# One merged last step in a fused attention and expert kernel, image rows sent earlier, and expert products taken half by half

## The chip, the cores and the metric

The kernel runs on one core of a Trainium2 chip. The metric is the device time of one execution in microseconds (us), as the median of the runs shown. The core's engines are TensorE (PE; its weight loads are listed apart as PEld), VectorE (DVE), ScalarE (ACT), GpSimd (POOL) and SyncE (SP), each with a queue that runs in program order. They wait for one another by semaphores. PE writes into eight banks of PSUM, which DVE and ACT read and so set free. Bulk data moves by DMA queues that SP fills; scattered rows move by indirect DMAs that POOL issues.

## The reference

32 images become 16 tokens each and are joined with 128 text tokens to sequences of 144 tokens by 192 features. Then follow one attention layer and one layer of experts, each behind a layer norm and added to its input.

```
h = tokenizer(x)                       # 32 x 16 x 192: shifted copies, norm over 3840 values, product
h = concatenate([h, txt], axis=1)      # 32 x 144 x 192
h = h + attention(layernorm(h))        # 12 heads of 64, causal, output product W_O
h = h + experts(layernorm(h))          # 8 experts, top 2, hidden width 768, exact gelu
# experts: logits -> top 2 -> softmax of the two; pos = running count of earlier
# tokens of the same expert; a token at pos >= 864 is dropped by that expert
```

The running count goes over all tokens in order, so an image token's place in its expert's table depends on the counts of all sequences ahead of it.

## The kernel before

**Set-up.** The first 90 us or so compute the image tokens and split the weights into a high and a low half-precision part. Nearly every product is a sum of such parts (`TERMS`, five matmuls for a contraction over 192 features).

**Attention.** The work is cut into 18 pairs (`NPAIR`). Pairs 0 and 1 hold the 512 image tokens (4 groups of 128), pairs 2 to 17 hold two sequences' text tokens each. The pairs run through a software pipeline of 24 steps, s = -1 to 22. In a step, a helper `f(off, n)` works on pair s - off and does nothing if there is no such pair. So in step s PE computes the projections of pair s (`item(0, 0..9)`, L679 and L685), the scores of pair s-1 (`scores`, L717 and L724), their transposes and products with V (`transpose_p` L736 to L740, `pv` L758 to L765), the last products of pair s-2, its transposed attention and the output product (`transpose_a` L783, `merge` L794), and the router and the counts of pair s-3 (`transpose_r` L808, `router` L818, `count` L830 to L836). The order of each engine's step is written out by hand in `step_pe`, `step_dve`, `step_act`, `step_pool` and `step_sp`. DVE takes the row maxima (L900), the copies out of PSUM (L910, L928, L938), the residual (L1002) and many small operations for the router and the slots; ACT the exponentials (L1364) and casts; POOL the low halves (L1520 to L1568), the square roots (`inv_h`, L1552) and the sends. In steps 18 to 22 fewer and fewer of the helpers have a pair left: step 18 still computes scores(1, 0..3) of pair 17, step 19 merges it, step 20 routes it.

**The banks that matter.** `po` takes the transposed attention, the merge, the router and the counts of three pairs in turn; `pj` (two) the projections, `sps` (two) the scores, `ptp` (two) the transposed weights, `ops` the products with V.

**Expert table.** A text row goes to its slot in the table `xg_d` as soon as its pair is counted (`send`, L1576, four sends a pair). Image rows need the counts of the sequences ahead. DVE computes their slots in `place_images` (L1311 to L1326), for groups 0 to 2 at the end of step 18 and for group 3 after the last step; POOL sends them (`send_image`, L1329, two sends a group), six in step 19 and two after the last step:

```
            if s == NPAIR:
                place_images(v, ch, 0, 3)
```

In `step_pool`, the six sends stand behind `inv_h(2)`, the square root of the pair before the previous one, and ahead of the next step's `low_r(3)` (L1568), the low halves that PE's router transposes need.

**Experts.** SP reads an expert's 864 rows from `xg_d` (L1704, L1705) once all sends have landed; PE transposes them (L1720), two blocks of 128 rows at a time. The experts are pipelined too: a step t computes 12 first products `q` of expert t (L1732; 128 hidden units times 432 rows, five matmuls), the gelu on ACT (L1761, L1766) and its low half on DVE (L1815), and, between them, the seven blocks `u` of expert t-1's second product (L1743, L1747; 19 matmuls, 128 rows times 192 features), as a table says:

```
        F2AT = {0: 0, 2: 1, 4: 2, 6: 3, 8: 4, 9: 5, 11: 6}
...
                    m, hf = divmod(q, 2)
...
                if two and q in F2AT:
                    u, tt, pr = F2AT[q], t - 1, 1 - par
                    if u == 0:
                        wait(pe, "hld", NQ * (tt + 1))
```

`hf` is the half of the rows, `m` the 128 hidden units: products 0 and 1 are the two halves of the same hidden units. A block of the second product takes all six `m` for 128 rows, so block 0 waits for all 12 (`hld`). The two banks of the second product (`po` and a `ptp`) alternate by `u`. DVE scales a block by its tokens' weights into `y` (`second`, L1804), and POOL adds it to the output in memory (L1837), expert t-1's first add after all adds of the expert before it. The transposes of expert t+1's rows follow products 7 to 10 (`PREP0`); DVE also splits weights (`w1_lo`, L596) after the subtractions of products 5 and 6. A first step (t = 0) has no second product, a last one (t = 8) no first product.

## Time and profile before

| what | value |
|---|---|
| median of 3 runs | 845.35 us (844.38 to 846.76) |
| the profiled execution | 847.61 us, span 845.7 us |
| busy share of the span | PE 87%, PEld 72%, DVE 76%, ACT 70%, POOL 61% |
| mean granted clock of PE | 0.945 |
| last pair's last row maxima end | 578.81 us |
| last pair's residual starts | 603.52 us |
| PE gets the first expert's rows | 638.54 us |
| second expert step starts, last of the first products ends | 659.46 us, 820.11 us |
| last add to the output ends | 840.68 us |

The span is the time between the first and the last instruction of the profiled execution; what its own time has beyond it, 1.9 us, lies around the program. Instants are counted from the span's start. A timeline row gives start, duration, engine, line, operation, output and inputs, and in brackets the engine's idle time ahead of it with the instruction or transfer that ended it. A granted clock of 1.00 is 2.4 GHz, one of 0.50 is 1.2 GHz.

### The profile page before, as it was taken

What the parts mean: (1) busy time and instruction counts of PE and PEld (TensorE: products, weight loads), DVE (VectorE), ACT (ScalarE), POOL (GpSimd) and SP (SyncE); (2) the same over time, 40 slices, a digit from 0 to 9 for tenths busy, and PEclk for the clock granted to TensorE, in tenths of its full rate; (3) what the DMA queues carried; (4) which work ended last, traced back from release to release, by engine and by line L of the source; (5) the groups of instructions that cost most, each with busy time, mean ns of one, the idle gap of its engine ahead of it and who ended that gap; (6) DMA issues with size and microseconds to landing.
All of it is one profiled execution on the core that took longest, in us unless ns stands there. A gap on an engine that the chain in (4) does not pass through costs nothing.

```text
span 845.7 us, 25377 instructions
## 1 busy us (share of the span) xinstructions
PE 735.6 (87%) x9539; PEld 612.3 (72%) x9539; DVE 639.2 (76%) x1830; ACT 590.9 (70%) x1383; POOL 514.5 (61%) x612
## 2 busy tenths in 40 slices
PE   3689389999999999999999999986407999999994
PEld 3689257888788888888888888865303677777774
DVE  7892368889999999999999999878253666666651
ACT  1775168888788888888888888874135776676660
POOL 7666425565577877778777787676460244445555
PEclk9899699999999999999999999989556999999998
DMA  9961113111111212112121131400105655665223
GB/s 282 253 152 29 47 58 100 36 39 28 24 45 49 55 30 55 49 49 55 31 55 49 50 90 41 122 27 15 34 8 166 161 116 125 148 144 92 30 28 40
DMA packets 97034, 63.60 MB, mean 75 GB/s; under 512 B 48046, under 2 KB 91547, under 8 KB 96656
## 3 DMA queue, kind: packets, MB, share of 16 engines
q1 hardware_dynamic: 85648, 51.24, 23.2%
q0 software_dynamic: 11264, 10.74, 7.7%
q8 instruction: 76, 1.25, 0.6%
q14 instruction: 46, 0.38, 0.2%
HBM read 39.60 MB, written 24.15 MB: 75 GB/s over the span
## 4 chain that ended last, share of the span: by engine, by line
PE 61%; DVE 8%; ACT 7%; issue 7%; POOL 4%; DMA 1%; POOLq 0%; ACTq 0%; SPq 0%; DVEq 0%
PE pj L679 9%; PE pj L1732 7%; PE po L794 6%; PE pj L685 6%; PE po L1747 5%; PE sps L717 4%; PE ptp L1747 4%; PE ops L1732 3%; PE po L783 2%; DVE xn L1037 2%; PE ptp L736 2%; PE ops L758 2%; PE ptp L737 2%; ACT p L1364 2%; PE sps L724 2%
## 5 line engine op out<-in xcount | busy, mean ns | idle before, releaser
L1837 POOL DMA_INDIRECT out<-y,tok x56 | 91.7, 1637 | 116.1 <-DVE y L1804 105.7
L1527 POOL TENSOR_TENSOR pl<-p,ph 128x384 f16<-128x384 f32 x144 | 131.8, 917 | 41.0 <-ACT ph L1382 38.5
L1364 ACT ACTIVATE p<-sps,nm 128x144 f32<-128x144 f32 (+1 forms) x432 | 128.8, 390 | 9.9 <-DVE nm L900 8.9
L679 PE MATMUL pj<-xt,wqkvh 128*128 128x256 f16 x648 | 107.3, 275 | 3.8 <-ACT xt L1418 1.5
L1815 DVE TENSOR_TENSOR h<-g,h 128x432 f16<-128x432 f32 x96 | 58.3, 607 | 68.7 <-ACT h L1766 68.6
L1576 POOL DMA_INDIRECT xg_d<-rows,sli x64 | 66.4, 1037 | 45.0 <-DVE sli L1227 35.8
L910 DVE COPY pt<-ptp 128x896 f16<-128x896 f16 (+1 forms) x144 | 86.1, 608 | 4.1 <-PE ptp L740 2.2
L938 DVE SCALAR_TENSOR_TENSOR qk<-pj,qk 128x512 f16<-128x512 f32 x108 | 73.6, 681 | 16.0 <-ACT qk L1347 15.0
L900 DVE TENSOR_REDUCE nm<-sps 128x3 f32<-128x432 f32 (+1 forms) x144 | 81.9, 590 | 4.9 <-PE sps L724 4.4
L1382 ACT ACTIVATE ph<-p 128x384 f16<-128x384 f32 x144 | 74.3, 537 | 15.3 <-PE ptp L740 13.9
L679 PE MATMUL pj<-xt,wqkvl 128*128 128x256 f16 x432 | 83.0, 274 | 0.0
L1536 POOL TENSOR_TENSOR a<-a 128x384 f16<-128x384 f32 x72 | 65.6, 911 | 21.1 <-ACT a L1392 20.1
L1347 ACT ACTIVATE qk<-pj 128x512 f16<-128x512 f32 x108 | 66.8, 618 | 13.5 <-PE pj L679 13.5
L679 PEld LDWEIGHTS pj<-xt,wqkvh 128*128 128x128 f16 x648 | 58.6, 98 | 17.1 <-ACT xt L1418 7.3
L1761 ACT ACTIVATE g<-pj,b1t 128x432 f32<-128x432 f32 x64 | 39.2, 613 | 41.2 <-PE pj L1732 41.2
L736 PE MATMUL ptp<-ident,ph 128*128 128x128 f16 x432 | 63.0, 220 | 0.9 <-POOL pl L1527 0.8
L794 PE MATMUL po<-woh,at 128*128 128x192 f16 x432 | 62.0, 253 | 1.3 <-DVE at L993 1.3
L737 PE MATMUL ptp<-ident,pl 128*128 128x128 f16 x432 | 62.9, 220 | 0.0
L1766 ACT ACTIVATE h<-g 128x432 f16<-128x432 f32 x96 | 54.0, 563 | 3.4
L765 PE MATMUL ops<-v,pt 128*128 128x65 f16 x432 | 54.5, 194 | 0.0
L764 PE MATMUL ops<-v,pt 128*128 128x65 f16 x432 | 54.5, 193 | 0.0
L794 PE MATMUL po<-wol,at 128*128 128x192 f16 x216 | 54.4, 252 | 0.0
(251 smaller groups left out, 2397.3 us busy)
## 6 DMA issues: line engine op xcount, KB each, us to landing
stage<-in_L_ffn_w SPq DMA_DIRECT2D x16, 384.0 KB, 6.2
xg_d<-zbuf SPq DMA_DIRECT2D x8, 588.0 KB, 5.5
xg<-xg_d SPq DMA_DIRECT2D x8, 588.0 KB, 4.6
stage<-in_L_ffn_w SPq DMA_DIRECT2D x8, 576.0 KB, 5.9
out<-h SPq DMA_DIRECT2D x36, 96.0 KB
vi<-vimg_d SPq DMA_DIRECT2D x192, 16.2 KB
hin<-in_txt SPq DMA_DIRECT2D x16, 192.0 KB, 2.8
hres<-in_txt SPq DMA_DIRECT2D x16, 192.0 KB, 3.1
```

What stands on the lines that cost most here:

```text
L679: mm = pe.matmul(bank[:, t * 256:(t + 1) * 256], (wqkvh, wqkvl)[w][:, b, c:c + P], xt[:, q, e, :], start=i == 0, stop=i == 4)
L736: pe.transpose(bank[:, r * P:(r + 1) * P], ph[:, u % 2, r, :], ident[:, :])
L737: mm = pe.transpose(bank[:, (3 + r) * P:(4 + r) * P], pl[:, u % 2, r, :], ident[:, :])
L794: mm = pe.matmul(po[:, j * D:(j + 1) * D], at[:, j, z, c, :], w[:, c, :], start=n == 0, stop=n == 17)
L900: v.tensor_reduce(nm[:, u % 2, :], sps[u % 2][:, 0:3 * SEQ].rearrange("p (r c) -> p r c", r=3)[:, :, lo:SEQ], X, ALU.max, negate=True).the ...
L910: v.tensor_copy(pt[:, u % 2, 0:n, :], ptp[u % 2][:, 0:n * P].rearrange("p (n c) -> p n c", n=n)).then_inc(S["ptv"], 1)
L1364: i = a.activation(p32[:, u % 2, r, lo:SEQ], sps[u % 2][:, r * SEQ + lo:(r + 1) * SEQ], ACT.Exp, bias=nm[:, u % 2, r:r + 1])
L1382: a.activation(ph[:, u % 2, :, :], p32[:, u % 2, :, IT:SEQ], ACT.Copy).then_inc(S["phd"], 1)
L1527: g.tensor_tensor(pl[:, u % 2, :, :], p32[:, u % 2, :, IT:SEQ], ph[:, u % 2, :, :], ALU.subtract).then_inc(S["pll"], 1)
L1732: mm = pe.matmul(f1b[q % 3][:, 0:HALF], (w1h, w1l)[w][:, par, b, m * P:(m + 1) * P], xgt[:, par, e, hf * HALF:(hf + 1) * HALF], start=n == ...
L1747: mm = pe.matmul(f2b[u % 2][0:BLK[u], 0:D], h16[:, pr, z, c, u * P:u * P + BLK[u]], w[:, pr, c, :], start=False, stop=n == 17)
L1837: g.indirect_dma_start(out, bass.IndirectOffsetOnAxis(ap=tok[0:n, 1 - par, u, :], axis=0), y2[0:n, 1 - par, u, :], None, compute_op=ALU.ad ...
```

## The change

**What it does.** Four things.

1. Steps 17 to 22 become one step, 17 (`TAIL`), in which pairs 14 to 17 are finished in an order of its own on PE, DVE, ACT and POOL. SP's order stays.
2. Image rows: the slots are computed for one group at a time (`place_img`, in seven pieces between other DVE work) in steps 10, 14 and twice in the last step. A group's two sends follow in steps 11 and 15 and in the last step (`image_after` gives the group of a pair).
3. Finer waits: `scores` waits for three evacuated projections and then for six, instead of six at once; `pv` for seven to ten in turn instead of ten at once; the write of the token numbers (`fill`) waits for their update.
4. Experts: the products go first through the six `m` of one half of the rows, then of the other. Blocks 0 to 2, which lie within the first half, run in the expert's own step after products 9 to 11, blocks 3 to 6 in the next.

```
+TAIL = 17
...
@@ -703,8 +704,9 @@
                 if not live(p):
                     return
                 j, hb = divmod(d, 2)
+                if d < 2:
+                    wait(pe, "pjl", 10 * p + 3 * (d + 1))
                 if d == 0:
-                    wait(pe, "pjl", 10 * p + 6)
                     if isb(p):
                         wait(pe, "kic", 2 * (p - 2) + 2)
...
                 if u % 2 == 0:
                     wait(pe, "ond", 4 * p + u // 2)
+                if u % 2 == 0:
+                    wait(pe, "pjl", 10 * p + 7 + u // 2)
                 if u == 0:
-                    wait(pe, "pjl", 10 * p + 10)
                     if isb(p):
                         wait(pe, "vil", 16 * 12 * (p - 1))
...
+            else:
+                scores(1, 0); transpose_a(2, 0, 0); transpose_p(2, 6); pv(2, 5); item(0, 0); transpose_p(2, 7); transpose_a(2, 0, 1); pv(2, 6)
...
+                transpose_a(2, 1, 1); pv(1, 2); pv(1, 3); merge(2, 0); merge(2, 1); transpose_p(1, 4); item(0, 4); transpose_p(1, 5)
+                scores(0, 0); item(0, 5); count(3); pv(1, 4); transpose_p(1, 6); transpose_a(1, 0, 0); item(0, 6); pv(1, 5)
...
+                merge(0, 1); count(1); transpose_r(0); router(0); count(0)
```

```
+            def place_img(off, k):
+                p = s - off
+                if not live(p) or image_after(p) is None:
+                    return
+                a = image_after(p)
+                t = slice(a, a + 1)
+                if k == 0:
+                    wait(v, "cpd", p + 1)
+                    if a == 0:
+                        ch.done(v.tensor_tensor(ppi[:, :], seli[:, :], iota8[:, :], ALU.mult), "pi")
+                        ch.after(v, "pi")
+                        ch.done(v.tensor_reduce(pki[:, 0:1], ppi[:, :], X, ALU.add), "pi")
+                        ch.after(v, "pi")
+                        ch.done(v.scalar_tensor_tensor(tidi[:, :], pki[:, 0:1].broadcast_to((P, 4)), float(SEQ - IT), ppos[:, :], ALU.mult,
+                                                       ALU.add), "pi")
+                    ch.done(v.tensor_tensor(selt[:, t, :, :], tb[:, 8 * a * NE:8 * (a + 1) * NE].rearrange("p (t j e) -> p t e j", t=1, j=8),
+                                            seli[:, :].unsqueeze(1).unsqueeze(1).broadcast_to((P, 1, NE, 8)), ALU.mult), "pi")
...
+                    ch.after(v, "pi")
...
+                if k == 6:
+                    v.tensor_tensor(slia[:, t, :], sla[:, t, :], ova[:, t, :], ALU.add).then_inc(S["sldi"], 1)
...
+                place_img(5, 0)
+                rowmax(1, 0)
+                rowmax(1, 1)
...
+                place_img(5, 1)
+                send_to(4)
+                next_ids(4)
...
+                place_img(5, 6)
...
+            else:
+                norm_h(3); both(4); low(1, 9); rowmax(1, 0); rowmax(1, 1); inv(2, 2); evac(2, 6); norm(2, 2)
...
+                place_img(0, 0); send_to(0); place_img(0, 1); next_ids(0); place_img(0, 2); place_img(0, 3); place_img(0, 4); place_img(0, 5)
+                place_img(0, 6)
+
+        def image_after(p):
+
+            t, r = divmod(p - NPAIR_A - 3, 4)
+            return t if r == 0 and t >= 0 else None
...
+            def send_img(off, kk):
+                p = s - off
+                if not live(p) or image_after(p) is None:
+                    return
+                t = image_after(p)
+                wait(g, "sldi", t + 1)
+                send_image(g, t, kk)
...
+                send_img(6, 0)
+                inv_x(-1)
...
+                send(4, 1, 1)
+                send_img(6, 1)
+                inv_h(2)
+                low_a(1, 1)
...
+            else:
...
+                send(2, 0, 0); low_a(0, 2); send(2, 0, 1); low_a(0, 3); send_img(4, 0); send(2, 1, 0); send(2, 1, 1); send_img(4, 1)
+                inv_h(0); send(1, 0, 0); send(1, 0, 1); low_r(0); send(1, 1, 0); send(1, 1, 1); send(0, 0, 0); send(0, 0, 1)
+                send(0, 1, 0); send(0, 1, 1); send_img(0, 0); send_img(0, 1)
```

```
-                    m, hf = divmod(q, 2)
+                    hf, m = divmod(q, 6)
...
-                if two and q in F2AT:
-                    u, tt, pr = F2AT[q], t - 1, 1 - par
+                if q in F2AT and (one, two)[F2AT[q][0]]:
+                    lag, u = F2AT[q]
+                    tt, pr = t - lag, (par + lag) % 2
+                    if u == 3:
+                        wait(pe, "hld", NQ * (tt + 1))
                     if u == 0:
...
                         wait(pe, "w2hd", 2 * (tt + 1))
...
-                if two and q - 1 in F2AT:
-                    second(F2AT[q - 1])
+                if two and q == 0:
+                    second(1, 2)
+                if q - 1 in F2AT and (one, two)[F2AT[q - 1][0]]:
+                    second(*F2AT[q - 1])
                 if prep and one and PREP0 <= q < PREP0 + NX:
...
-                second(NB - 1)
-
...
-        F2AT = {0: 0, 2: 1, 4: 2, 6: 3, 8: 4, 9: 5, 11: 6}
+        F2AT = {0: (1, 3), 2: (1, 4), 3: (1, 5), 5: (1, 6), 9: (0, 0), 10: (0, 1), 11: (0, 2)}
...
+        def run(f, last=TAIL):
+
+            for s in range(-1, last + 1):
                 f(s, s % 2)

...
             def _(sp):
-                run(lambda s, par: step_sp(sp, s, par))
+                run(lambda s, par: step_sp(sp, s, par), NPAIR + 4)
                 sp.wait_ge(S["outd"], 32 * NPAIR)
...
-                for kk in range(2):
-                    send_image(g, 3, kk)
                 g.wait_ge(S["outd"], 32 * NPAIR)
...
                 run(lambda s, par: step_dve(v, ch, s, par))
```

**The order on POOL, end of the attention phase.** `xg_d<-rows,sli` is a send of text rows, `xg_d<-rimg,slia` one of image rows, `rstd` the square root, `rows<-xn,rows` the low halves for the router, `a<-a` the low halves of the attention rows. Before, from the low halves of the pair ahead of the last to the adds of the experts:

```order
L1568 TENSOR_TENSOR rows<-xn,rows 128x2x192
L1576 DMA xg_d<-rows,sli 6912x196
L1536 TENSOR_TENSOR a<-a 128x384
L1576 DMA xg_d<-rows,sli 6912x196
L1536 TENSOR_TENSOR a<-a 128x384
L1576 DMA xg_d<-rows,sli 6912x196 x2
L1552 TENSOR_TENSOR rstd<-ve,halfc 128x2
L1329 DMA xg_d<-rimg,slia 6912x196 x6
L1568 TENSOR_TENSOR rows<-xn,rows 128x2x192
L1576 DMA xg_d<-rows,sli 6912x196 x8
L1329 DMA xg_d<-rimg,slia 6912x196 x2
L1837 DMA out<-y,tok 5472x192 x56
```

After, the same stretch (line numbers of the changed kernel):

```order
L1641 TENSOR_TENSOR rows<-xn,rows 128x2x192
L1649 DMA xg_d<-rows,sli 6912x196
L1609 TENSOR_TENSOR a<-a 128x384
L1649 DMA xg_d<-rows,sli 6912x196
L1609 TENSOR_TENSOR a<-a 128x384
L1389 DMA xg_d<-rimg,slia 6912x196
L1649 DMA xg_d<-rows,sli 6912x196 x2
L1389 DMA xg_d<-rimg,slia 6912x196
L1625 TENSOR_TENSOR rstd<-ve,halfc 128x2
L1649 DMA xg_d<-rows,sli 6912x196 x2
L1641 TENSOR_TENSOR rows<-xn,rows 128x2x192
L1649 DMA xg_d<-rows,sli 6912x196 x6
```

Between the last square root and the last low halves six image sends are gone and two text sends have come; two image sends now stand ahead of the square root, singly.

**The order on PE, where the last pair's scores begin.** `sps` rows are scores, `ptp` transposed weights, `ops` products with V, `pj` projections, `po` with `oh` counts. Before, the last pair's first scores follow the whole of step 17:

```order
L765 MATMUL ops<-v,pt 128x65
L717 MATMUL sps<-qk 128x144 x18
L724 MATMUL sps<-maskt,identd 128x3x128 x2
L724 MATMUL sps<-maskt,identd 128x3x64 x2
L783 MATMUL po<-ident,a 128x128 x6
L758 MATMUL ops<-vi,pt 128x195 x2
L763 MATMUL ops<-v,pt 128x65
```

After, they stand among the previous pair's work, with five of the last pair's ten projections still to come:

```order
L742 MATMUL ptp<-ident,pi 128x128
L719 MATMUL sps<-qk 128x144 x18
L726 MATMUL sps<-maskt,identd 128x3x128 x2
L726 MATMUL sps<-maskt,identd 128x3x64 x2
L680 MATMUL pj<-xt,wqkvh 128x256 x3
L680 MATMUL pj<-xt,wqkvl 128x256 x2
L680 MATMUL pj<-xt,wqkvh 128x256 x3
L680 MATMUL pj<-xt,wqkvl 128x256 x2
L833 MATMUL po<-oh,ones 128x24
L834 MATMUL po<-oh,tri 128x8
```

Half of the last pair's projections (`pj`) and the count of an earlier pair (`po<-oh`) now come behind its first scores.

**The order on PE, first expert step, products 9 to 11.** Before:

```order
L1720 MATMUL sps<-ident,xg 128x128 x6
L1732 MATMUL pj<-xgt,w1h 128x432 x3
L1732 MATMUL pj<-xgt,w1l 128x432 x2
L1720 MATMUL sps<-ident,xg 128x128 x6
L1732 MATMUL pj<-xgt,w1h 128x432 x3
L1732 MATMUL pj<-xgt,w1l 128x432 x2
L1720 MATMUL sps<-ident,xg 128x96 x3
L1732 MATMUL ops<-xgt,w1h 128x432 x3
L1732 MATMUL ops<-xgt,w1l 128x432 x2
L1732 MATMUL pj<-xgt,w1h 128x432 x3
L1732 MATMUL pj<-xgt,w1l 128x432 x2
L1743 MATMUL po<-b2r,ones 128x192
```

Product 9 (`pj`) is followed by two blocks' transposes, product 10, the last transposes, product 11 (`ops`), then the next step's product 0 and block 0 of the first expert. After:

```order
L1823 MATMUL ops<-xgt,w1h 128x432 x3
L1823 MATMUL ops<-xgt,w1l 128x432 x2
L1811 MATMUL sps<-ident,xg 128x128 x6
L1823 MATMUL pj<-xgt,w1h 128x432 x3
L1823 MATMUL pj<-xgt,w1l 128x432 x2
L1837 MATMUL po<-b2r,ones 128x192
L1841 MATMUL po<-w2h,h 128x192
L1841 MATMUL po<-w2l,h 128x192
```

Block 0 of the first expert (`po<-b2r,ones` and the rows below it) now stands behind product 9 of the same step, ahead of the next transposes.

## Rows read from the trace of the kernel before

**Rows 1.** The page's 40 slices of 21.14 us: busy tenths, granted clock in tenths.

```profile
PE   3689389999999999999999999986407999999994
...
PEclk9899699999999999999999999989556999999998
```

**Rows 2.** Busy time by stretch: us, PE, PEld, DVE, ACT, POOL, PEclk, DMA share, GB/s.

```profile
504.80:530.80 26.00, 25.87 (x396) 22.12 (x391) 24.68 (x78) 22.23 (x63) 19.54 (x29) 1.00 0.30 75
530.80:578.80 48.00, 43.16 (x659) 36.72 (x657) 38.10 (x121) 35.07 (x101) 32.70 (x47) 0.93 0.22 58
578.80:603.50 24.70, 15.66 (x180) 13.29 (x177) 14.43 (x60) 7.14 (x17) 13.02 (x17) 0.72 0.04 13
578.80:582.80 4.00, 2.54 (x57) 2.45 (x54) 3.56 (x14) 2.88 (x10) 3.31 (x6) 1.00 0.18 59
582.80:586.70 3.90, 2.36 (x35) 1.67 (x31) 3.63 (x14) 0.15 (x1) 2.95 (x5) 1.00 0.00 0
603.50:641.90 38.40, 4.41 (x51) 3.40 (x52) 16.86 (x71) 8.46 (x12) 19.55 (x18) 0.54 0.19 55
659.40:799.70 140.30, 139.31 (x1284) 107.89 (x1284) 90.63 (x228) 100.86 (x175) 65.85 (x41) 1.00 0.53 112
```

**Rows 3.** Waits of PE, 540 to 645 us: total us, times, longest us.

```profile
PE sps L1720 <- DMA xg<-xg_d: 19.6, 1, 19.6
PE po L808 <- POOL rows L1568: 10.3, 1, 10.3
```

**Rows 4.** Timeline, last two pairs: start, us, engine, line, operation [idle before, releaser].

```profile
546.38 0.26 PE L794 MATMUL po<-woh,at 128*128 128x192 f16 x1
...
547.88 0.33 PE L758 MATMUL ops<-vi,pt 128*128 128x195 f16 x2
...
577.70 1.11 DVE L900 TENSOR_REDUCE nm<-sps 128x3 f32<-128x432 f32 x2
...
597.89 0.34 PE L794 MATMUL po<-woh,at 128*128 128x192 f16 x1 [0.65 <-DVE at L993]
...
603.52 0.56 DVE L1002 SCALAR_TENSOR_TENSOR h<-po,hres 128x384 f32<-128x384 f32 x1 [4.95 <-PE po L794]
```

**Rows 5.** Timeline from the last pair's square root to the first expert rows.

```profile
605.37 0.72 POOL L1552 TENSOR_TENSOR rstd<-ve,halfc 128x2 f32<-128x2 f32 x1 [7.38 <-DVE ve L1027]
...
606.28 1.04 POOL L1329 DMA_INDIRECT xg_d<-rimg,slia  x1 [0.20 <-issue]
...
613.72 0.92 POOL L1568 TENSOR_TENSOR rows<-xn,rows 128x384 f16<-128x384 f32 x1
...
622.28 0.16 DVE L1227 TENSOR_TENSOR sli<-sl,ov 128x4 int32<-128x4 f32 x1 [2.00 <-DMA xg_d<-rows,sli]
...
638.54 2.60 PE L1720 MATMUL sps<-ident,xg 128*128 128x128 f16 x21 [19.56 <-DMA xg<-xg_d]
```

**Rows 6.** Timeline of the experts: first and second step, DVE, the end.

```profile
655.59 0.51 PE L1720 MATMUL sps<-ident,xg 128*128 128x128 f16 x6 [1.05 <-DVE xgt L1776]
...
659.46 0.71 PE L1732 MATMUL pj<-xgt,w1h 128*128 128x432 f16 x3 [1.41 <-DVE xgt L1776]
...
660.37 0.25 PE L1743 MATMUL po<-b2r,ones 128*128 128x192 f16 x1
...
661.90 0.61 DVE L1815 TENSOR_TENSOR h<-g,h 128x432 f16<-128x432 f32 x1 [1.81 <-ACT h L1766]
...
720.29 0.95 DVE L596 SCALAR_TENSOR_TENSOR w1l<-stage,w1h 128x768 f16<-128x768 f32 x1
...
820.11 0.25 PE L1743 MATMUL po<-b2r,ones 128*96 128x192 f16 x1
...
822.91 0.24 PE L1743 MATMUL po<-b2r,ones 128*128 128x192 f16 x1 [1.07 <-DVE y L1804]
...
824.48 0.25 PE L1743 MATMUL ptp<-b2r,ones 128*128 128x192 f16 x1
...
828.12 1.55 POOL L1837 DMA_INDIRECT out<-y,tok  x1 [2.52 <-DMA out<-y,tok]
...
839.24 1.44 POOL L1837 DMA_INDIRECT out<-y,tok  x1 [0.30 <-issue]
```

485 lines of the change are left out of this document (259 added, 226 removed).

## The prediction

> **What bounds the kernel now.** I read the busy slices of the page first [rows 1]. TensorE (PE) is at 9 tenths nearly everywhere, except in the set-up's slices, in slices 27 to 31, where attention hands over to the experts, and in the last one. From 8 or 9 its clock falls to 5 or 6 in slices 29 to 31. So a saving must come from the hand-over or the end; elsewhere an edit can only cost.
>
> The busy time by stage [rows 2] gives sizes. A steady step (the first row, step 16) takes 26.0 us with PE busy 25.87 and VectorE (DVE) 24.68: PE sets it, and DVE has 5% left. Step 17 starts at 530.8 us. From there to the last row maxima (578.8 us) lie 48.0 us with DVE busy 38.10; then 24.7 us to the end of the last pair's attention, PE busy 15.66 at a mean clock of 0.72; then 38.4 us in which PE works 4.41. The six middle expert steps take 140.3 us with PE busy 139.31: 23.4 us each, PE-bound.
>
> The waits of PE [rows 3] say what ends last in the hand-over: 19.6 us for the expert rows from memory, 10.3 us for GpSimd (POOL), which computes the last pair's low halves.
>
> **The attention drain.** The change takes steps 17 to 22 into one step, in which the last pair's scores and softmax run among the previous pair's. Nothing is left out: the instruction counts are those of before, but for the image-row arithmetic.
>
> T is the instant at which the last residual starts, 603.52 us now [rows 4]. Bounds: DVE's work from 530.8 to 603.5 is 38.10 + 14.43, less 3.63 for the image-row arithmetic that ran there (582.8 to 586.7) plus 1.7 for one image group that runs in the new step (below), so 50.6 us. At a steady step's share, 24.68/26.00 = 0.949, that is 53.3 us, so T is 584.1 at the best [rows 2]. At the worst nothing overlaps better: 603.5. Between them: the work ahead of the last row maxima, 38.10 + 1.5, at 0.949 takes 41.7 us, so the maxima end at 572.5. Behind them stands a chain (exponentials, low halves on POOL, transposes, products with V, normalizing, merge) that took 603.52 - 578.81 = 24.7 us [rows 4]. In it were 3.8 us of image-row arithmetic on DVE, now gone, and two merges that took 5.6 us (597.89 to 603.52) where step 17's took 1.5 us each (546.38 to 547.88). At the full clock 2.6 us go. 24.7 - 3.8 - 2.6 = 18.3, so T = 590.8. I take this value, because both steady steps [rows 2] and the new order fill DVE and PE from two pairs at once. **Gain 12.7 us**, ends 0 and 19.4.
>
> The 2.6 us hang on the clock. The chain's 24.7 us show 0.72 on the mean, but its first 4 us, ahead of the image arithmetic, show 1.00 with PE busy 2.54 of 4.00 [rows 2]. In the new step PE has some 12 us of work in that chain of 18 (15.66 at a clock of 0.72 is 11 to 12 at full speed), the same share, so I keep the full clock. The Trainium skill (TensorE: Matmul & The Clock Gate, Part 1) says that throttled is the default state, and that activity releases it. By that the merges, which follow a serial stretch, would stay at half speed and T would be 593.4, 2.6 us later.
>
> **From T to the experts.** Now: the square root ends at 606.09, six image sends run on POOL from there, and the low halves that PE waits for start at 613.72. The slots are written at 622.28 after 2.00 us of waiting for sends to land, and PE gets the first expert rows at 638.54, T + 35.0 [rows 5]. In the new order two image sends and the last two sends of the pair before the previous one stand ahead of the square root. At 7.6 us for six (606.09 to 613.72) they need 1.27 each; they wait for nothing of the last pair, and its last transposes and two merges cover them. Behind the square root stand two sends (2.6 us) instead of six (7.6): 5.0 us saved. The previous pair's last sends are issued while PE, ScalarE and DVE work through the router, so most of the 2.00 us goes: 1.6 saved. The last pair's small DVE operations now also stand behind one more pair's count, 0.2 lost. The six sends at the end stay. **Gain 6.4 us**, ends 4 and 8.
>
> **The image rows in the steady steps.** Two groups of the arithmetic (9 small DVE operations each, 3 more for the first; 3.63 us for three groups at once) move into steps 10 and 14, and two sends each into steps 11 and 15. Cover: DVE has 26.00 - 24.68 = 1.3 us per step, POOL 6.5 us [rows 2]. Four operations on DVE past that cover delay the evacuations that PE waits for. I take **1.0 us lost**, ends 0 and 3 (all of it on the path).
>
> The finer waits of scores and products with V are met earlier than the old ones; in a steady step the values come from the step before, so they cost nothing there. DMA queues: SP's order is as it was.
>
> **The experts.** A first product of 432 rows takes 0.91 us (659.46 to 660.37), a block of the second 1.57 (822.91 to 824.48) [rows 6]. Each expert keeps its 12 products and 7 blocks; blocks 0 to 2 now run in the expert's own step after products 9, 10, 11, blocks 3 to 6 in the next.
> - First step: PE stood 1.05 us after product 9 and 1.41 before the second step's start at 659.46, since row copies on DVE were late and no blocks lay between. Three blocks, 4.7 us, now fill that time, so the second step starts 4.7 - 2.5 = **2.2 us later**.
> - Middle steps: block 0 shares its bank with block 6 of the expert before, whose scaling stands on DVE behind the subtraction of product 6 and a weight split of 0.95 us [rows 6]. Product 6 ends 7 x 0.91 + 4 x 1.57 = 12.65 us after the step's start; the subtraction follows 1.5 us later at the earliest (660.37 to 661.90), at 14.5 with ScalarE's own splits between; then it, the split and the scaling, 0.5, 0.9 and 0.4 us, and a hand-over of 0.14 (as before 822.91) make 16.45. PE is there at 16.06 (three products and two groups of transposes, 3.4, more). That is 0.4 us of waiting, and 0.1 at block 2: **0.5 us x 6 = 3.0 us lost**, ends 0 and 7.
> - The end: now the last product ends at 820.11, the last expert's first add starts at 828.12, after 2.52 us of waiting for the adds before to land, and seven at 1.86 us end at 840.68, 20.6 us after that product [rows 6]. In the new order the adds of the expert before are issued half a step earlier. Three of the last expert's are due at +0.2, +2.7 (its scaling stands behind the last subtraction, which ends at +2.1) and +4.5, four more follow at 1.86: the end is at +13.4. **Gain 7.2 us**, ends 5 and 8.
> Together 7.2 - 2.2 - 3.0 = **2.0 us**, ends -4 and 6.
>
> **The sum.** 12.7 + 6.4 - 1.0 + 2.0 = 20.1 us. The profiled execution took 847.61 us, 1.9 more than its span, and would take 827.5. The median of the three shown runs is 2.3 us lower, 845.35, so I forecast **825 us**.
>
> **The rivals.**
> - *DVE-bound drain* (T = 584.1): 6.7 us better, 818 us. For it: steady steps reach that share. Against: the chain behind the last maxima is serial. 12%.
> - *The drain doesn't overlap*: the change would then not do what it says. One bank (po) takes transposes, merge, router and counts of three pairs in turn, and in-order queues pass each pair's wait on to the other. The maxima stay at 578.8, T = 578.8 + 18.3 = 597.1: 831 us. For it: between 530.8 and 578.8 us DVE is busy 79%, not 95, though step 17 is in it. Against: a steady step takes three pairs through the same bank with PE busy 25.87 of 26.00 us [rows 2]. 15%.
> - *Halves stall the experts*: 1.5 us a step instead of 0.5, by the DVE queue above; 6 us more, 831 us. For it: two hand-overs come out within 0.4 us of PE. 8%.
> - *The clock stays low through the drain* (slower): some 50 us of PE work lie in it (43.16 + 15.66, less what the low clock adds). If gaps between the two last pairs let the clock fall to 0.50, each us of work so run costs another. The 20.1 us are used up by 20.1 us of work at half clock, and the kernel is slower by more than 0.3% from 22.6 us. With all the second half's 25 us at half clock the time is 850 us. For it: slice 29, busy 4 tenths, shows a clock of 5. Against: slices 27 and 28 keep 8 and 9 at busy shares of 8 and 6, and the new step fills them better [rows 1]. 3%. By the Trainium skill (same page and part) this would follow if the new step left gaps like those of slice 29; the clock of the drain in the next profile shows it.
>
> **How the numbers follow.** My forecast has 60%, the rivals 12, 15, 8 and 3; 2 are left for what I don't see. The range takes the best drain with no stall of the experts at its low end (815) and the drain without overlap with stalls in part at its high end (836). 0.3% (2.5 us) is about what a measurement tells from no change. Faster by more: 93%, within: 3%, slower: 4%.
>
> **What would show it.** In the profile after: one dip of the busy slices, about two slices narrower; the last residual at 585 to 597 us; no image send between the last square root and the low halves; PE's wait for expert rows still near 20 us, its wait at the router's transposes 5 us instead of 10; the middle expert steps at 23.4 to 24.5 us; the last add 13 us after the last first product. I am wrong if the clock in the drain is under 0.8, if the expert steps exceed 25 us, or if steps 10 to 15 grow by over 1 us each.

## The result and the profile after

The changed kernel takes **836.23 us** (median of 4 runs, 835.63 to 837.20), the kernel before 845.55 us beside it (4 runs, 844.38 to 846.76): a ratio of 0.9892, 95% interval 0.9876 to 0.9907. It is faster, as forecast, but by 9.3 us where 20.3 were forecast, and it lies 0.2 us above the range's high end.

The profiled execution took 835.63 us, with a span of 833.6 us. Page, slices of 20.84 us:

```profile
PE   3699389999999999999999999988606999999995
...
PEclk9799599999999999999999999999856999999998
```

The low slices are now 27 to 31 with 8, 8, 6, 0, 6 tenths where they were 8, 6, 4, 0, 7 [rows 1]: hardly narrower, not two slices narrower as forecast. The same stretches as in [rows 2], cut at the same events (step 16, step 17 to the last row maxima, on to the last residual, on to the first expert product, the six middle expert steps; columns as there; the last row's cuts lie 0.14 us behind the starts of the first products, 653.42 and 794.65 us):

```profile
509.20:535.60 26.40, 25.62 (x389) 21.91 (x383) 25.08 (x78) 22.00 (x63) 19.65 (x29) 1.00 0.31 75
535.60:582.90 47.30, 41.12 (x650) 34.96 (x647) 45.63 (x137) 34.03 (x99) 33.71 (x48) 0.96 0.23 59
582.90:603.15 20.25, 13.98 (x190) 11.91 (x187) 13.57 (x50) 7.65 (x19) 13.67 (x17) 0.83 0.07 23
603.15:634.46 31.31, 4.41 (x52) 3.41 (x52) 15.64 (x64) 8.46 (x12) 13.58 (x12) 0.58 0.18 49
653.56:794.79 141.23, 140.10 (x1286) 107.13 (x1284) 91.74 (x229) 100.87 (x174) 69.04 (x43) 1.00 0.56 110
```

The second row is the one to stop at. From the start of step 17 to the last row maxima 48.0 us have become 47.3, although scores and softmax of two pairs overlap, and DVE's busy time has risen from 38.1 to 45.6 us, for 137 instructions where there were 121 (the forecast was 39.6 us). PE's waits from the start of step 17 to the first expert product, columns as in [rows 3]:

```profile
PE sps L1811 <- DMA xg<-xg_d: 17.3, 1, 17.3
PE po L811 <- POOL rows L1641: 5.6, 1, 5.6
PE po L797 <- DVE at L1009: 5.4, 3, 2.7
```

The router's low halves cost 5.6 us instead of 10.3 and the expert rows 17.3 instead of 19.6 [rows 3]. New is a wait of merges for DVE, 5.4 us in three pieces. The instants that answer to [rows 4 to 6], timeline of the changed kernel:

```profile
603.15 0.56 DVE L1018 SCALAR_TENSOR_TENSOR h<-po,hres 128x384 f32<-128x384 f32 x1 [4.49 <-PE po L797]
...
608.72 0.95 POOL L1641 TENSOR_TENSOR rows<-xn,rows 128x384 f16<-128x384 f32 x1
...
614.93 0.15 DVE L1244 TENSOR_TENSOR sli<-sl,ov 128x4 int32<-128x4 f32 x1
...
631.08 2.60 PE L1811 MATMUL sps<-ident,xg 128*128 128x128 f16 x21 [17.28 <-DMA xg<-xg_d]
...
653.42 0.71 PE L1823 MATMUL pj<-xgt,w1h 128*128 128x432 f16 x3
...
827.14 1.44 POOL L1930 DMA_INDIRECT out<-y,tok  x1 [0.31 <-issue]
```

With the residual of pair 14 (526.66 us before, 531.51 after) as a mark, the two spans differ term by term:

| stretch | before | after | measured | forecast |
|---|---|---|---|---|
| start to pair 14's residual | 526.66 | 531.51 | +4.4, and 0.4 there from the first pair on | +1.0 |
| on to the last residual | 76.86 | 71.64 | -5.2 | -12.7 |
| on to PE's first expert rows | 35.02 | 27.93 | -7.1 | -6.4 |
| on to the end of the last add | 202.14 | 197.50 | -4.6 | -2.0 |
| the span (sum, and 5.0 us behind the last add in both) | 845.7 | 833.6 | -12.1 | -20.1 |

(The profiled execution of before lies 2 us above its median, that of the changed kernel 0.6 below, so the medians show 9.3 of the 12.1.) The two last terms are right or better. The first is outside its ends, and the second lost more than half. Of the signs that the prediction named, the last residual comes at 603.15 us and not at 585 to 597, and steps 10 and 14 grew by 1.8 and 1.3 us where over 1 was to mean that it is wrong. The experiments ask why.

### The profile page after: what moved, and what is told of

The parts are those of the page before. It is cut to its first block, busy times and chain, and to the rows that moved or that the text cites. A ratio compares the mean times of both kernels' runs of the same rounds, so it can differ in the third digit from the quotient of the medians.

```text
span 833.6 us, 25419 instructions
## 1 busy us (share of the span) xinstructions
PE 731.6 (88%) x9539; PEld 607.3 (73%) x9539; DVE 650.0 (78%) x1848; ACT 590.8 (71%) x1383; POOL 513.3 (62%) x612
## 4 chain that ended last, share of the span: by engine, by line
PE 58%; DVE 13%; ACT 8%; issue 6%; POOL 3%; DMA 1%; POOLq 0%; ACTq 0%; DVEq 0%; SPq 0%
PE pj L680 9%; PE po L797 7%; PE pj L686 6%; PE pj L1823 5%; PE po L1841 4%; PE ptp L1841 4%; PE sps L719 4%; PE ops L1823 3%; DVE xn L1053 3%; PE po L786 2%; PE ptp L738 2%; DVE nm L916 2%; PE ops L761 2%; PE ptp L739 2%; ACT p L1424 1%
```

## Two places where DVE stands still

Timeline of the changed kernel, DVE and POOL in the last step, and the PE row that waits:

```profile
571.21 3.32 DVE L1227 TENSOR_SCALAR tid<-tid 128x2 f32<-128x2 f32 x1
...
571.84 0.93 POOL L1600 TENSOR_TENSOR pl<-p,ph 128x384 f16<-128x384 f32 x1
...
572.71 0.92 POOL L1609 TENSOR_TENSOR a<-a 128x384 f16<-128x384 f32 x1
...
573.58 0.91 POOL L1600 TENSOR_TENSOR pl<-p,ph 128x384 f16<-128x384 f32 x1
...
577.74 0.34 PE L797 MATMUL po<-woh,at 128*128 128x192 f16 x1 [2.74 <-DVE at L1009]
```

Adding a constant to 128 x 2 token numbers takes 3.32 us, 0.16 at the median. It ends when the third of three POOL subtractions ends that follow each other without a pause. Row maxima and copies that PE needs stand behind it in DVE's queue, and PE waits 2.74 us. At 550.66 us a one-hot comparison takes 2.48 us in the same manner, and PE waits 2.05 us:

```profile
550.31 0.97 POOL L1649 DMA_INDIRECT xg_d<-rows,sli  x1 [0.30 <-issue]
...
550.66 2.48 DVE L1114 TENSOR_TENSOR oh<-iota,ix 128x32 f16<-128x32 f32 x1
...
551.28 1.80 POOL L1600 TENSOR_TENSOR pl<-p,ph 128x384 f16<-128x384 f32 x2
...
554.39 0.26 PE L797 MATMUL po<-woh,at 128*128 128x192 f16 x1 [2.05 <-DVE at L1009]
```

Take as an operation's usual time the median of its form (operation, tiles and shape) in the same trace. From the start of step 17 to the last row maxima DVE's operations take 7.3 us more than that, against 1.2 us in the kernel before: 6.0 of the 7.5 us by which DVE's busy time rose there, and 1.5 are left for the added work, as the prediction had it. And in step 10:

```profile
355.32 0.91 POOL L1600 TENSOR_TENSOR pl<-p,ph 128x384 f16<-128x384 f32 x1
...
356.00 1.36 DVE L1269 TENSOR_TENSOR posa<-posa,cimg 128x8 f32<-128x8 f32 x1
...
356.42 0.90 POOL L1609 TENSOR_TENSOR a<-a 128x384 f16<-128x384 f32 x1
...
359.62 0.51 PE L786 MATMUL po<-ident,a 128*128 128x128 f16 x6 [0.94 <-DVE lg L1064]
```

`posa`, a sum over 128 x 8 values of the image arithmetic, takes 1.36 us because of POOL's next subtraction; the logits are copied late, and PE waits 0.94 us.

**Theory.** Small operations of DVE that have all inputs in SBUF stand still while POOL works through subtractions without a pause. The change put more of them, and denser, beside such runs. **Rivals.** DVE is simply full in the merged step; POOL's own time is on the path; the image work costs its time wherever it stands.

## The experiments

In the table, the difference is to the kernel before, measured beside it on the same chip. "Steps" are the intervals between the residuals that end steps 10, 12, 14 and 16 (26.4 us without image work); "drain" is the time from the residual of pair 15 to the last one. Instants and intervals are those of one profiled execution of each kernel. The first residual comes at 155.5 to 157.5 us in these profiles, ahead of all that the experiments edit, so intervals are compared and not instants.

| kernel | median, us | difference | steps 10, 12, 14, 16 | drain |
|---|---|---|---|---|
| before | 845.55 | | 26.41, 26.40, 26.41, 26.40 | 50.46 |
| changed | 836.23 | -9.3 | 28.20, 27.10, 27.74, 27.05 | 45.57 |
| e1 no early images | 834.30 | -12.3 | 26.42, 26.42, 26.41, 26.41 | 47.62 |
| e2 old experts | 840.98 | -5.6 | 28.20, 27.08, 27.72, 27.04 | 47.32 |
| e3 sends in gap | 835.84 | -10.7 | 28.19, 26.45, 27.74, 26.41 | 45.54 |
| e4 old steps | 838.77 | -7.8 | 28.21, 27.09, 27.74, 27.06 | 47.88 |
| e5 ids in fill | 837.10 | -8.9 | 28.20, 27.41, 27.73, 27.06 | 45.84 |
| e6 one-hot later | 836.02 | -9.9 | 28.21, 27.10, 27.73, 27.07 | 45.95 |
| e7 both | 835.98 | -10.0 | 28.20, 27.40, 27.74, 27.05 | 45.82 |
| e8 hold clock | 835.97 | -10.0 | 28.21, 27.10, 27.74, 27.08 | 44.48 |
| e9 POOL gaps | 835.77 | -9.5 | 28.19, 27.10, 27.74, 27.06 | 45.89 |
| e10 no low runs | 828.78 | -16.4 | 28.21, 27.10, 27.74, 27.07 | 40.99 |
| e11 images moved | 836.67 | -8.6 | 28.81, 26.44, 26.46, 26.41 | 46.01 |
| e12 all of these | 834.12 | -11.1 | 28.81, 26.44, 26.47, 26.40 | 45.45 |
| e13 POOL waits | 831.55 | -14.5 | 28.22, 27.42, 27.75, 27.07 | 41.33 |
| e14 | 828.10 | -18.0 | 26.46, 26.76, 26.48, 26.40 | 40.50 |
| e15 | 824.98 | -21.7 | 26.52, 26.76, 26.54, 26.41 | 40.49 |

### The parts of the change, one undone at a time

**e1**, image groups 0 and 1 neither placed nor sent (the three operations that stood ahead of group 0 now stand ahead of group 2, in step 17):

```
-                place_img(5, 0)
...
-                send_img(6, 0)
...
-                send_img(6, 1)
```

> The changed kernel without the slots and the sends of image groups 0 and 1 (steps 10, 11, 14, 15). It leaves their rows out of the expert table. In the trace of the changed kernel the residuals of steps 10, 12, 14 and 16 come 1.79, 0.70, 1.33 and 0.65 us late, 4.5 us together. Theory: that work is the only cause; these four steps take 26.4 us like the others and the kernel is 4.4 us faster than the changed one, near 831.8 us. Rival (the term of the forecast): the image work costs 1.0 us and the rest is something else in these steps; then near 835.2 us and steps 12 and 16 stay long.

The four steps went back to 26.4 us: the image work is their only cause, and its 4.4 us are confirmed. The last residual came only 2.4 us earlier and the median, 834.3 us, missed the expected 831.8, because the drain took 47.6 us instead of 45.6: its two intervals ran at a granted clock of 0.87 and 0.75, in the changed kernel at 0.93 and 0.83.

**e2**, the expert loops of before in the changed kernel:

```
-                    hf, m = divmod(q, 6)
+                    m, hf = divmod(q, 2)
...
-        F2AT = {0: (1, 3), 2: (1, 4), 3: (1, 5), 5: (1, 6), 9: (0, 0), 10: (0, 1), 11: (0, 2)}
+        F2AT = {0: 0, 2: 1, 4: 2, 6: 3, 8: 4, 9: 5, 11: 6}
```

> The changed kernel with the expert loops of before (both halves in turn, all blocks in the next step). By the instants of the two traces the new expert order gains 7.1 us at the end and loses 1.6 in the first step and 0.9 in the six middle ones, 4.7 us together: near 840.9 us. By the forecast's term it gains 2.0: near 838.2 us.

840.98 us, and PE's expert rows to the last add take 202.18 us instead of 197.50: the new expert order is worth 4.7 us. The drain, which this edit does not touch, took 47.3 us, at the clocks of e1 (0.87 and 0.75): a drain in one profile is uncertain by some 2 us.

**e3**, both image sends ahead of the first text send:

```
                 low_r(3)
+                send_img(6, 0)
+                send_img(6, 1)
                 send(4, 0, 0)
...
-                send_img(6, 0)
                 inv_x(-1)
...
-                send_img(6, 1)
                 inv_h(2)
```

> The changed kernel with both image sends of steps 11 and 15 moved ahead of the first text send, where POOL stands idle for 3.1 us. Theory: steps 12 and 16 are late because the second send stands ahead of the square root that the next step's first DVE operation waits for; both take 26.4 us again, 1.3 us faster in all, near 834.9 us. Rival: a send costs its time on POOL wherever it stands, or these steps are late for another reason: no change, 836.2 us.

Steps 12 and 16 fell from 27.10 and 27.05 us to 26.45 and 26.41: 0.65 us each came from the sends that stood ahead of the square root. The time leaves it open: 835.84 us is 10.7 us under the kernel before on its chip, where the changed kernel was 9.3 under, but the intervals of the two ratios overlap (0.9851 to 0.9898, and 0.9876 to 0.9907). The profiled execution was the slowest of the four (837.38 us); in it the set-up ended 1.3 us later, and step 17 took 27.72 us instead of 26.07. The granted clock shows why. Windows behind PE's wait of 2.0 us near 552 us, columns as in [rows 2], first the changed kernel, then e3:

```profile
553.00:557.00 4.00, 2.61 (x32) 2.61 (x33) 4.00 (x15) 2.07 (x7) 3.43 (x6) 1.00 0.07 23
557.00:561.00 4.00, 4.00 (x60) 3.48 (x58) 3.80 (x17) 2.09 (x6) 2.01 (x3) 1.00 0.34 96
```

```profile
553.00:557.00 4.00, 2.46 (x20) 2.38 (x21) 4.00 (x13) 1.94 (x7) 3.52 (x6) 0.79 0.07 23
557.00:561.00 4.00, 4.00 (x42) 3.79 (x40) 2.15 (x11) 1.24 (x4) 0.65 (x2) 0.79 0.04 13
```

After the same wait the clock stayed at 1.00 in one profile and was 0.79 in the other, where the merges then took longer. The step with this wait took 25.8 to 26.5 us in some profiles and 27.6 to 27.7 in others (e3, e8, e11; 0.79 over the 8 us behind the wait in all three). So a standstill of DVE costs its own time and, by the clock, sometimes about 1.6 us more. The clock goes with the spread of the runs of one kernel too: in e1 (831.95 to 836.06 us) the mean granted clock was 0.951 in the two shorter and 0.947 in the two longer.

**e4**, the old steps instead of the merged one:

```
-TAIL = 17
+TAIL = 99
...
-        def run(f, last=TAIL):
+        def run(f, last=NPAIR + 5):
```

> The changed kernel without the merged last step: steps 17 to 23 run in the order of the others, with image groups 2 and 3 in steps 18, 19, 22 and 23. Theory: the merged step is worth little by itself, because DVE stands still in it behind POOL; what came ahead of the last residual came from the image arithmetic that left the way (3.9 us). Then the last residual is 46 to 48 us behind that of pair 15 (45.6 in the changed kernel, 50.5 before) and the kernel takes 837 to 840 us. Rival: the overlap itself carries the gain: 50 us behind that of pair 15, and 841 us or more.

838.77 us, a drain of 47.88 us: of the 4.9 us that the changed kernel's drain gained over before, 2.6 come without the merged step. They lie behind the last row maxima (22.1 us to the last residual instead of 24.7), where the image arithmetic had stood. The merged step as it stands is worth 2.3, or only 0.3 to 0.6 against e1's and e2's drains.

### Take away what was caught

**e5**, the token numbers computed inside the write, no operation that raises them; **e6**, the one-hot of pair 14 behind the next two row maxima; **e7**, both:

```
-                    ch.after(v, "tid")
-                    ch.done(v.tensor_copy(r_[:, :, TC], tid[:, :]), "row")
+                    ch.done(v.tensor_scalar(r_[:, :, TC], tid[:, :], float(2 * SEQ * (p - NPAIR_A)), None, ALU.add), "row")
...
-                one_hot(3); place_img(4, 3); rowmax(1, 6); evac_a(2, 1); rowmax(1, 7); low(0, 2); low(0, 3); inv(1, 1)
+                place_img(4, 3); rowmax(1, 6); evac_a(2, 1); rowmax(1, 7); one_hot(3); low(0, 2); low(0, 3); inv(1, 1)
```

> The changed kernel with the token numbers computed from the first pair's inside the write of the row, so that the small operation that raised them (it stood still for 3.16 us in the last step) is gone. Theory: DVE's small operations on SBUF operands wait while POOL works on operands there; the 3.16 us, PE's gap of 2.74 us behind them and the half clock that follows (1.5 us or more) go, and the last residual is 41 to 43.5 us behind that of pair 15, against 45.5 to 47.6 in the four profiles with the merged step; the kernel takes 832 to 834 us. Rival: DVE's queue is merely full and the wait passes to the next operation; 45 us or more and 835 to 837 us.

> The changed kernel with the one-hot operation of pair 14 in the last step (it stood still for 2.3 us) put behind the next two row maxima. Theory: PE's gap of 2.04 us there goes, unless the operation meets another run of POOL work at its new place; the last residual comes 43 to 44.5 us behind that of pair 15 and the kernel takes 834 to 835 us. Rival: the wait moves with it or passes to another operation; no change.

> The edits of the two runs before together. Theory: both gaps of PE go, 4.8 us, and the clock stays at 1.00 until the last pair's serial end: 39 to 41.5 us behind the residual of pair 15, and 829.5 to 832 us. Rival (a full DVE queue): no more than the better of the two alone.

All three failed as cures: drains of 45.8 to 46.0 us. Timeline of e5, DVE and POOL:

```profile
573.24 2.85 DVE L1090 TENSOR_TENSOR dl<-mx 128x16 f32<-128x16 f32 x1
...
573.40 0.93 POOL L1591 TENSOR_TENSOR pl<-p,ph 128x384 f16<-128x384 f32 x1
...
574.27 0.92 POOL L1600 TENSOR_TENSOR a<-a 128x384 f16<-128x384 f32 x1
...
575.14 0.91 POOL L1591 TENSOR_TENSOR pl<-p,ph 128x384 f16<-128x384 f32 x1
```

and of e6:

```profile
550.94 2.41 DVE L1271 TENSOR_TENSOR ohpa<-ohimg,posa 128x16 f32<-128x16 f32 x1
...
551.51 1.80 POOL L1600 TENSOR_TENSOR pl<-p,ph 128x384 f16<-128x384 f32 x2
...
554.77 0.17 DVE L1114 TENSOR_TENSOR oh<-iota,ix 128x32 f16<-128x32 f32 x1
```

The one-hot, moved, takes 0.17 us; the operation that now stands in its place (`ohpa`) takes 2.41, and in e5 the logits' difference `dl` takes 2.85. Each ends with the run of POOL's subtractions. The operation caught is whichever comes next, so this spoke for the rival's words (the wait passes on) without telling a full DVE from one kept out.

### Take away the run

**e9**, a one-column memset on POOL ahead of and between the subtractions of both runs; **e10**, five of the subtractions left out, a one-column memset in the place of each (four as shown, the fifth in `low_a`):

```
-                low_p(1, 4); low_p(1, 5); low_i(1, 4); ...
+                gap(0); low_p(1, 4); gap(1); low_p(1, 5); gap(2); low_i(1, 4); ...
...
```

```
+                if s == TAIL and (off, u) in ((1, 4), (1, 5), (0, 2), (0, 3)):
+                    g.memset(pl[:, u % 2, 0, 0:1], 0.0).then_inc(S["pll"], 1)
+                    return
```

> The changed kernel with seven one-column memsets on POOL between the subtractions of the two runs at which DVE stood still in the last step. Theory, with POOL holding on from one subtraction to the next: DVE gets in at a memset, so its two long waits fall from 2.3 and 3.2 us to 1.2 us or less each, PE's gaps from 2.0 and 2.7 to about 1, and the last residual comes 2 to 4 us earlier, 42 to 44 us behind that of pair 15; 832.5 to 834.5 us. Rival: a memset on POOL keeps DVE out as a subtraction does; both waits stay and grow by the memsets' time, 836 to 837 us.

> The changed kernel without five of POOL's subtractions in the last step (the low halves of four softmax blocks and of one attention block), those of the two runs; it leaves these low halves out. Theory: the two long waits of DVE go, and with them PE's gaps of 2.0 and 2.7 us and the half clock behind them; the last residual comes 39.5 to 42 us behind that of pair 15 and the kernel takes 830 to 832.5 us. Rival: DVE and PE are held by something else there; the two waits stay in length, 45 us and 835 us or more.

Timeline of e9:

```profile
550.06 2.55 DVE L1115 TENSOR_TENSOR oh<-iota,ix 128x32 f16<-128x32 f32 x1
...
550.67 0.12 POOL L1654 MEMSET rest<- 128x1 f32 x1
...
550.73 0.93 POOL L1601 TENSOR_TENSOR pl<-p,ph 128x384 f16<-128x384 f32 x1
...
551.58 0.12 POOL L1654 MEMSET rest<- 128x1 f32 x1
551.63 0.93 POOL L1601 TENSOR_TENSOR pl<-p,ph 128x384 f16<-128x384 f32 x1
```

The memsets are there, 0.12 us each, and DVE's one-hot still waits for the last subtraction: the rival for e9 held. e10 held for the theory: the one-hot takes 0.19 us and the token numbers 0.15, PE's two waits are gone, the drain is 40.99 us and the time 828.78 us.

**e13**, nothing left out: POOL waits ahead of each run until DVE's small operations of that moment are done (with e5's token numbers).

```
-                low_p(1, 4); low_p(1, 5); ...
+                wait(g, "mhd", s - 3 + 1); low_p(1, 4); low_p(1, 5); ...
...
-                ... send(3, 0, 0); low_p(0, 2); ...
+                ... send(3, 0, 0); wait(g, "dld", s - 2 + 1); low_p(0, 2); ...
...
-                one_hot(3); place_img(4, 3); rowmax(1, 6); ...
+                place_img(4, 3); one_hot(3); rowmax(1, 6); ...
...
-                top(2); next_ids(3); top_at(2); shift(2); chosen(2); ...
+                top(2); top_at(2); chosen(2); shift(2); ...
```

> The changed kernel, nothing left out, with two waits on POOL in the last step: ahead of each of the two runs of subtractions it waits until DVE's small operations of that moment are done (the one-hot and a piece of the image arithmetic, then the logits' difference), the token numbers folded into the write of the row. Theory: DVE is kept out only while POOL works without a pause, so both long waits go as they did without the five subtractions, where the last residual came 41.0 us behind that of pair 15; here 40.5 to 43 us, and the kernel takes 829.5 to 832.5 us. Rival: what those subtractions cost was POOL's own time on the path; then 45 us and 835 us or more.

Timeline of e13, the one-hot and the logits' difference at the same places:

```profile
550.76 0.18 DVE L1114 TENSOR_TENSOR oh<-iota,ix 128x32 f16<-128x32 f32 x1
...
551.24 1.79 POOL L1591 TENSOR_TENSOR pl<-p,ph 128x384 f16<-128x384 f32 x2
...
569.24 0.18 DVE L1090 TENSOR_TENSOR dl<-mx 128x16 f32<-128x16 f32 x1
...
569.51 0.90 POOL L1591 TENSOR_TENSOR pl<-p,ph 128x384 f16<-128x384 f32 x1 [0.21 <-DVE dl L1090]
```

0.18 us each; POOL loses 0.21 us at its second wait. The drain is 41.33 us and the time 831.55 us, 14.5 us under the kernel before (ratio 0.9830, 0.9813 to 0.9846). POOL's own time was not what cost: with all its work done, the drain is within 0.4 us of that without it. Nor was it the new places of DVE's operations alone, since e5 to e7 had moved or removed them without the waits and gained nothing.

### The clock at the end, and the image work

**e8**, 14 products without use in PE's gaps ahead of the last two merges:

```
-                transpose_p(0, 7); pv(0, 6); transpose_r(1); pv(0, 7); router(1); transpose_a(0, 1, 0); transpose_a(0, 1, 1); merge(0, 0)
+                transpose_p(0, 7); hold(5); pv(0, 6); transpose_r(1); pv(0, 7); router(1); hold(2); transpose_a(0, 1, 0); hold(5); transpose_a(0, 1, 1); hold(2); merge(0, 0)
```

> The changed kernel with 14 products without use (128 x 384 into a free bank) in four gaps of PE ahead of the last two merges. They change nothing that is computed. Theory: the last two merges, which take 4.4 us at half clock and 3.1 at the full one, run at the full clock, and the last residual comes 1.3 us earlier, near 44.3 us behind that of pair 15. Rival: the clock does not rise for it, and the products cost what they take, up to 1 us more.

The last interval fell from 19.77 to 18.41 us, the drain to 44.48: 1.1 to 1.4 us, as expected. The time does not show it; in the profiled execution step 17 took 27.63 us (a clock of 0.79 behind the first standstill).

**e11**, e3's sends, the first piece of the image arithmetic behind two row maxima and the next three where POOL is idle; **e12**, that with the memsets and the products without use:

```
-                place_img(5, 0)
                 rowmax(1, 0)
                 rowmax(1, 1)
+                place_img(5, 0)
...
                 address(4)
+                place_img(5, 1)
                 low(0, 0)
                 inv(2, 2)
-                place_img(5, 1)
+                place_img(5, 2)
                 send_to(4)
                 next_ids(4)
+                place_img(5, 3)
```

> The changed kernel with both sends of steps 11 and 15 in POOL's idle time, and in steps 10 and 14 the first piece of the image arithmetic behind the first two row maxima and the next three in the stretch in which POOL is idle. Theory: the 1.79, 0.70, 1.33 and 0.65 us of steps 10, 12, 14 and 16 fall to 0.5 at most each, 1.0 together, so 3 us or more are won ahead of step 17 and the kernel takes 832.5 to 834.5 us, less what the last step's clock takes back. Rival: the arithmetic itself fills DVE, wherever it stands: steps 10 and 14 stay at 28.2 and 27.7 us.

> The moved image work, the memsets on POOL and the 14 products without use ahead of the last merges together. By the theories 3.4 + 3 + 1.3 us: 827 to 831 us. If the memsets don't let DVE in, 831 to 833 us.

Steps 12, 14 and 16 take 26.4 to 26.5 us, so the arithmetic of a group is free at these places. Step 10 rose to 28.81 us: there the variance `ve` met a send and two subtractions. So e11 missed its 832.5 to 834.5 us (836.67). e12 adds the held clock; its 834.12 us lie 1.1 above the 831 to 833 expected if the memsets don't help.

**e14** is e13 with e8's products, e11's image work and the three operations that serve all groups moved to step 4; **e15** adds

```
                 low_a(2, 2)
+                if s in (10, 11, 14, 15):
+                    wait(g, "stat", s + 2)
                 send(4, 0, 1)
```

> The run before, with the moved image work (its first three operations, the same for all groups, now in step 4), both sends of steps 11 and 15 in POOL's idle time, and the 14 products without use ahead of the last merges. Theory: steps 10, 12, 14 and 16 take 26.4 to 26.6 us each (4 us less than in the changed kernel), the merges run at the full clock (1.3 us): 825 to 828 us. Rival: other small operations meet POOL's runs at the new instants, as ve did in step 10 of the kernel with the moved image work; 829 us or more.

> The run before with one wait more on POOL, in steps 10, 11, 14 and 15: ahead of the second text send it waits for the variance of the next pair (ve), the operation that met POOL's work in step 11 there (2.2 us) and in step 10 of the kernel with the moved image work. Theory: step 11 falls from 29.99 us to 26.4 to 27.0, the steps 10 to 16 together cost 0.7 us or less over 26.4 each, and the kernel takes 824 to 826 us. Rival: POOL falls behind by its waiting, and what PE then waits for from POOL costs the same; 827.5 us or more.

In e14 the steps with image work take 26.4 to 26.8 us, but step 11 takes 29.99. Its timeline:

```profile
383.95 0.99 POOL L1647 DMA_INDIRECT xg_d<-rows,sli  x1 [0.17 <-issue]
...
384.62 2.16 DVE L996 TENSOR_SCALAR ve<-mv 128x2 f32<-128x2 f32 x1
...
384.96 0.94 POOL L1607 TENSOR_TENSOR a<-a 128x384 f16<-128x384 f32 x1
...
385.83 0.93 POOL L1598 TENSOR_TENSOR pl<-p,ph 128x384 f16<-128x384 f32 x1
...
386.86 0.51 PE L786 MATMUL po<-ident,a 128*128 128x128 f16 x6 [1.87 <-DVE lg L1068]
```

`ve` stands still from inside a send to the end of the second of POOL's subtractions, and PE waits 1.87 us. With that wait on POOL `ve` takes at most 0.35 us in e15: step 11 takes 26.40 us, and the steps 10 to 16 together 0.6 us over 26.4 each. It is the fastest kernel here and leaves nothing out: **824.98 us** (824.02 to 826.53), 0.9748 of before on its chip (0.9730 to 0.9766). Its page:

```profile
PE   3699289999999999999999999999608999999995
...
PEclk9799599999999999999999999999957999999998
```

Slices 27 to 31 show 9, 9, 6, 0, 8 where before showed 8, 6, 4, 0, 7 [rows 1].

## Why the prediction was wrong, point by point

**The drain: the failed step.** The sum put the 39.6 us of DVE work ahead of the last maxima (38.10 + 1.5) at a steady step's share, 0.949, and got 41.7 us; behind the maxima it put 18.3. Measured: 47.3 and 20.2. The second is mis-sized by the clock. The last two merges, in the changed kernel and with the clock held in e8 (columns as in [rows 2]):

```profile
598.72:603.11 4.39, 4.39 (x36) 4.02 (x36) 0.00 (x0) 0.00 (x0) 1.95 (x2) 0.70 0.09 27
```

```profile
600.15:603.30 3.15, 3.14 (x36) 2.92 (x36) 0.00 (x0) 0.00 (x0) 2.01 (x3) 1.00 0.04 9
```

The sum had taken the full clock, 3.0 us. With the clock held the whole stretch is 18.7 to 18.9 us in e8, e14 and e15 and 19.3 in e12. So the sentence that PE's share would keep the full clock fell. By the Trainium skill (TensorE: Matmul & The Clock Gate, Part 1) throttled is the default state, which activity releases, and the prediction read from it that the merges would run at half speed for 2.6 us more; here the clock was 0.50 in their first 1.8 us and 1.00 in their last 1.6, and it cost 1.3. The first is the error that counts. DVE's work of 39.6 us took 45.6, because the sum put at nothing what DVE waits for POOL (6.0 us more than before). Without the two long standstills the merged step does what the sum said. The same stretch in e13, with the same operations but the token numbers' (columns as in [rows 2]):

```profile
535.57:576.52 40.95, 39.32 (x649) 33.86 (x647) 39.93 (x134) 33.33 (x98) 31.78 (x47) 1.00 0.25 67
```

DVE is busy 39.9 us, the clock 1.00, and the last maxima end 41.0 us after the step's start (40.8 in e10, 41.6 in e14 and e15), where 41.7 were forecast. The rival of the drain that doesn't overlap had the right outcome for the maxima (578.8 us stays 578.8; here 48.0 us stay 47.3) and the wrong cause: it named PE's bank, and e10 and e13 show DVE and POOL.

The profile of before held a hint: [rows 2] give DVE 79% and POOL 68% busy (32.70 of 48.00 us) in that stretch, and both shares rise when it is filled (98% and 78% in e13). A rule in the Trainium skill (SBUF — State Buffer, Who interferes with whom) says that a DVE operation with two inputs in SBUF, or a copy, cast or scalar operation in its fast modes, waits while GpSimd holds the pair of ports that they share, and that a reduction does not. The traces agree in kind: from 150 us to the last residual, every operation that took over 0.3 us more than its form usually does, in the profiles of the kernels of the table, had its inputs in SBUF; the one PSUM reader, `lg`, stood behind `ve`. None was a row maximum. By that rule moving such operations beside POOL's work has a cost, and the prediction did not weigh it.

**The image rows: the failed step.** The sentence "Four operations on DVE past that cover" priced the arithmetic at its durations, some 0.1 to 0.2 us for most operations, and the sends at nothing, with ends of 0 and 3; together they cost 4.4 us. By e3, 1.3 of it were the sends, one of which I had put beside POOL's 6.5 us of spare time without asking what it stood ahead of (the square root, on which the next step's first DVE operation waits). The rest, 3.1 us, were the operations that hold up the row maxima (0.74 and 0.28 us of PE waiting in steps 10 and 14) and the one caught by POOL (0.94 in each). Where they don't meet POOL they are nearly free, as the cover of 1.3 us said: in e15 steps 10 to 16 take 0.6 us over 26.4 each, sends included.

**From the last residual to the experts: right.** 7.1 us against 6.4. Two sends instead of six behind the square root, PE's wait 5.6 us (forecast 5), no wait at the last slots, the rows 17.3 us late (forecast near 20).

**The experts: right in sign and parts, low in size.** The first step lost 1.4 us (forecast 2.2: 17.54 us from its first product to the next step before, 18.96 after). The end gained 7.0 us (forecast 7.2: from the start of the last full step to the end of the last add 40.92 us, now 33.93). The six middle steps lost 0.9 us, 23.54 us each, where 3.0 were forecast: the hand-overs of blocks 0 and 2 came out at 0.15 us a step, not 0.5. The rival of stalling experts did not come.

**Chances.** The sign was given 93%. Neither the rival of the low clock came (0.96 and 0.83 in the drain, 0.93 and 0.72 before) nor that of the DVE-bound drain. The sum missed because two terms shared one cause that none of the rivals held, though not for all of their errors (7.5 and 3.4 us; 1.9 of the first lie behind the maxima, most of it the clock, and 1.3 of the second are sends). So the errors had the same sign, and the range was built as if each erred for itself. That the time lies only 0.2 us outside it is luck: the two last terms came out 3.3 us better than forecast and hid as much of the miss.

## What to carry to other kernels

In this kernel a DVE operation of 0.16 us was cheap only where its neighbours on POOL let it run: before placing small operations with SBUF operands, look at what POOL does at that instant, and price the row at the length of POOL's unbroken run. When one such operation stood still, moving it passed the standstill on to the next (e5 to e7); two waits that held POOL's runs back until the small operations were done cost 0.2 us here and gave 5 us (e13). In a stretch that is to be filled better, add the engines' conflicts to their busy times before dividing by a steady share.

## What was not expected of the hardware

- DVE did not get in between POOL's instructions: over three subtractions of 0.9 us in a row it waited 3.32 us, and memsets of 0.12 us between them changed nothing (2.55 and 3.45 us in e9). That section of the Trainium skill (SBUF — State Buffer, Who interferes with whom) tells of the wait for one whole instruction, and of a GpSimd instruction that only writes as no hindrance to two inputs; here the wait went over several instructions and over such memsets. A memset by itself did not hold it: in e10, with memsets in the subtractions' place, the one-hot took 0.19 us.
- A standstill begins before the subtraction's recorded start, while a send still runs: at 550.66 us in the changed kernel, 0.62 us ahead of the subtraction. In e13, where POOL was held by a semaphore behind that send, the same one-hot, 0.51 us into the send (0.35 in the changed kernel), took 0.18 us. Whether the queued subtraction or an early recorded end is the cause stays open.
- After one and the same wait of PE of 2.0 us the granted clock was 1.00 in some executions and 0.8 in others, worth up to 1.6 us in one step.
